# Counting edges in batches of two tiles, with the second block's one-hot rows ahead of the message products

## The diff under test

Batches hold two edge tiles instead of four, and there are two one-hot buffers instead of four, since the buffers are as many as the tiles of a batch. A block counts at least two batches. TensorE's first tile of a block starts the sums itself; the three opening products with zeros are gone, and one closing product of 128 columns is left of three. The messages and weighted sums have three buffers instead of two. VectorE makes three messages, masks block 0's logarithms, makes block 1's one-hot rows, works out the batch norm's constants, and only then runs the loop of products and low halves, with each product one step ahead of the low half.

```diff
-            BATCH = 4
+            BATCH = 2
             BATCHES = -(-(R + 1) // BATCH)
...
+            AHEAD = 3
...
-                msg = sb(ctx, "msg", [P, 2, D], F32)
-                both = sb(ctx, "both", [P, 2, WIDE], F32)
+                msg = sb(ctx, "msg", [P, AHEAD, D], F32)
+                both = sb(ctx, "both", [P, AHEAD, WIDE], F32)
...
-                        step(v.tensor_scalar(span[:, 2:3], span[:, 1:2], span[:, 0:1], 1.0, ALU.subtract, ALU.max))
+                        step(v.tensor_scalar(span[:, 2:3], span[:, 1:2], span[:, 0:1], 2.0, ALU.subtract, ALU.max))
...
                         def message(i):
                             v.wait_ge(x_in[i], 16)
-                            if i >= 2:
-                                v.wait_ge(prods, i - 1)
-                            v.tensor_scalar(msg[:, i % 2], x[:, i], 0.0, EPS_MSG, ALU.max, ALU.add).then_inc(msgs, 1)
+                            if i >= AHEAD:
+                                v.wait_ge(prods, i - AHEAD + 1)
+                            v.tensor_scalar(msg[:, i % AHEAD], x[:, i], 0.0, EPS_MSG, ALU.max, ALU.add).then_inc(msgs, 1)
...
-                        message(0)
-                        message(1)
+                        for i in range(AHEAD):
+                            message(i)
+                        mask_logs(0)
+                        one_hots(1)
+                        bn_work_out(v)
+                        product(0)
                         for i in range(T):
-                            product(i)
-                            if i + 2 < T:
-                                message(i + 2)
+                            if i + 1 < T:
+                                product(i + 1)
                             low(i)
-                        mask_logs(0)
-                        for b in range(1, T):
+                            if i + AHEAD < T:
+                                message(i + AHEAD)
+                        mask_logs(1)
+                        for b in range(2, T):
                             one_hots(b)
-                            if b >= 2:
-                                finish(b - 2)
-                            if b == 1:
-                                bn_work_out(v)
+                            finish(b - 2)
                             mask_logs(b)
...
                             if b:
                                 pe.wait_ge(logged, 2 * b)
-                            for a, z in CHUNKS:
-                                pe.matmul(ps[:, a:z], zeros[:], iota[:, a:z], start=True, stop=False,
-                                          skip_group_check=True)
-                            with pe.Fori(0, batches) as j:
+                            def batch(j, first):
                                 for k in range(BATCH):
                                     pe.wait_ge(hot_ready, (past + j) * BATCH + (k + 1))
                                     for a, z in CHUNKS:
-                                        mm = pe.matmul(ps[:, a:z], hot_dst[:, k], hot_src[:, k, a:z], start=False,
-                                                       stop=False, skip_group_check=True)
+                                        mm = pe.matmul(ps[:, a:z], hot_dst[:, k], hot_src[:, k, a:z],
+                                                       start=first and k == 0, stop=False, skip_group_check=True)
                                     mm.then_inc(hot_free, 1)
-                            for a, z in CHUNKS:
-                                mm = pe.matmul(ps[:, a:z], zeros[:], iota[:, a:z], start=False, stop=True,
-                                               skip_group_check=True)
+
+                            batch(0, True)
+                            with pe.Fori(1, batches) as j:
+                                batch(j, False)
+                            mm = pe.matmul(ps[:, 0:P], zeros[:], iota[:, 0:P], start=False, stop=True,
+                                           skip_group_check=True)
                             mm.then_inc(block_done, 1)
...
                         def weigh(i):
                             act.wait_ge(msgs, i + 1)
-                            if i >= 2:
-                                act.wait_ge(los, i - 1)
+                            if i >= AHEAD:
+                                act.wait_ge(los, i - AHEAD + 1)
...
-                        weigh(0)
-                        weigh(1)
+                        for i in range(AHEAD):
+                            weigh(i)
                         for i in range(T):
                             high(i)
-                            if i + 2 < T:
-                                weigh(i + 2)
+                            if i + AHEAD < T:
+                                weigh(i + AHEAD)
```

More of the change, by code:

```diff
@@ L274, in one_hots @@
                             first = v.value_load(table[0:1, b:b + 1], min_val=0, max_val=BATCHES - 1)
-                            batches = v.value_load(table[0:1, b + T:b + T + 1], min_val=1, max_val=BATCHES)
+                            batches = v.value_load(table[0:1, b + T:b + T + 1], min_val=2, max_val=BATCHES)
                             past = v.value_load(table[0:1, b + 2 * T:b + 2 * T + 1], min_val=0, max_val=T * BATCHES)
                             with v.Fori(0, batches) as j:
-                                t = ((first + j) * BATCH).with_bounds(min_val=0, max_val=BATCH * (BATCHES - 1))
+                                t = ((first + j) * BATCH).with_bounds(min_val=0, max_val=BATCH * BATCHES)
                                 for k in range(BATCH):
@@ L291, in message @@
                             v.wait_ge(x_in[i], 16)
-                            if i >= 2:
-                                v.wait_ge(prods, i - 1)
-                            v.tensor_scalar(msg[:, i % 2], x[:, i], 0.0, EPS_MSG, ALU.max, ALU.add).then_inc(msgs, 1)
+                            if i >= AHEAD:
+                                v.wait_ge(prods, i - AHEAD + 1)
+                            v.tensor_scalar(msg[:, i % AHEAD], x[:, i], 0.0, EPS_MSG, ALU.max, ALU.add).then_inc(msgs, 1)
                         def product(i):
                             v.wait_ge(exps, i + 1)
-                            v.scalar_tensor_tensor(out=both[:, i % 2, D:WIDE], in0=both[:, i % 2, 0:D],
-                                                   scalar=inv_peak[:], in1=msg[:, i % 2], op0=ALU.mult,
+                            v.scalar_tensor_tensor(out=both[:, i % AHEAD, D:WIDE], in0=both[:, i % AHEAD, 0:D],
+                                                   scalar=inv_peak[:], in1=msg[:, i % AHEAD], op0=ALU.mult,
                                                    op1=ALU.mult).then_inc(prods, 1)
@@ L303, in low @@
                             v.wait_ge(his, i + 1)
-                            v.tensor_tensor(lo[:, i], both[:, i % 2], hi[:, i], ALU.subtract).then_inc(los, 1)
+                            v.tensor_tensor(lo[:, i], both[:, i % AHEAD], hi[:, i], ALU.subtract).then_inc(los, 1)
                         def finish(i):
@@ L379, in count @@
                         def count(b):
-                            batches = pe.value_load(table[0:1, b + T:b + T + 1], min_val=1, max_val=BATCHES)
+                            batches = pe.value_load(table[0:1, b + T:b + T + 1], min_val=2, max_val=BATCHES)
                             past = pe.value_load(table[0:1, b + 2 * T:b + 2 * T + 1], min_val=0, max_val=T * BATCHES)
@@ L465, in weigh @@
                             act.wait_ge(msgs, i + 1)
-                            if i >= 2:
-                                act.wait_ge(los, i - 1)
-                            act.activation(both[:, i % 2, 0:D], msg[:, i % 2], ACT.Exp, bias=shift[:],
+                            if i >= AHEAD:
+                                act.wait_ge(los, i - AHEAD + 1)
+                            act.activation(both[:, i % AHEAD, 0:D], msg[:, i % AHEAD], ACT.Exp, bias=shift[:],
                                            scale=tcol[:]).then_inc(exps, 1)
@@ L472, in high @@
                             act.wait_ge(prods, i + 1)
-                            act.activation(hi[:, i], both[:, i % 2], ACT.Copy).then_inc(his, 1)
+                            act.activation(hi[:, i], both[:, i % AHEAD], ACT.Copy).then_inc(his, 1)
                         def save(i):
```

## The computation

```python
def _L0_gnn_ref(x, edge_index, batch, t, W1, b1, bn_gamma, bn_beta, bn_mean, bn_var, W2, b2):
    src, dst = (edge_index[0], edge_index[1])
    msg = jax.nn.relu(x[src]) + EPS_MSG
    alpha = segment_softmax(msg * t, dst, N)
    agg = jax.ops.segment_sum(msg * alpha, dst, num_segments=N)
    out = agg + x
    ...
x = _layernorm(x + _L0_gnn_ref(x, edge_index, ...), axis=-1)
```

## Where the time went without the edit

| what | value |
|---|---|
| median of 3 runs | 2797.34 us (2792.51 to 2803.57) |
| the profiled execution's own time | 2804.12 us |
| its span in the trace | 2802.2 us |
| busy share of the span: PE, PEld, DVE, ACT, POOL | 87%, 57%, 59%, 37%, 5% |
| 17.0 to 42.7 us (block 0): PE busy, DVE busy, granted clock | 17.06, 22.62 us, 0.88 |
| 42.7 to 90.3 us (message loop): PE, DVE, ACT busy, clock | 1.33, 35.33, 25.35 us, 0.50 |
| 90.3 to 105.0 us (block 1's count): PE, DVE busy, clock | 14.49, 14.04 us, 0.86 |
| 130 to 155 us (count and products): PE, DVE busy, clock | 25.00, 17.14 us, 1.00 |
| products of the count (line 391) | 612 in three per tile, 204 tiles |

### Profiler output for the unedited kernel

One profiled execution on the slowest core, in us unless ns is written; L12 is line 12 of the kernel. 1 busy time (PEld: TensorE's weight loads), 2 busy tenths in 40 slices (PEclk: granted clock), 3 DMA queues, 4 the chain that ended last, 5 costly groups with the idle time before them and its releaser, 6 DMA issues. The chain is left out here.

```text
span 2802.2 us, 41104 instructions
## 1 busy us (share of the span) xinstructions
PE 2430.3 (87%) x15637; PEld 1610.6 (57%) x15637; DVE 1645.9 (59%) x3100; ACT 1040.2 (37%) x1708; POOL 143.0 (5%) x106
## 2 busy tenths in 40 slices
PE   3799879795969799966996897997889979999988
PEld 1344434462434455534664566996866569998655
DVE  6776544435242677757326765864653358996367
ACT  3333310212221333332213334654543346775344
POOL 0000010100000000022420000000000000000000
PEclk7899989997979899987998998999899989999999
DMA  1111120303010300011005004532500046663031
GB/s 58 51 48 60 40 91 0 128 0 117 0 61 0 128 10 9 0 55 48 1 1 193 20 1 140 188 122 75 184 29 1 1 149 225 226 226 113 1 117 39
DMA packets 53883, 207.14 MB, mean 74 GB/s; under 512 B 6209, under 2 KB 8749, under 8 KB 53602
## 3 DMA queue, kind: packets, MB, share of 16 engines
q1 hardware_dynamic: 51634, 195.56, 19.7%
q0 software_dynamic: 2096, 9.47, 1.0%
HBM read 183.31 MB, written 21.70 MB: 73 GB/s over the span
## 5 line engine op out<-in xcount | busy, mean ns | idle before, releaser
L1495 PE MATMUL ps<-feat,t3a_pt_hi 128*128 128x128 f32 x1600 | 195.7, 278 | 0.0
L1495 PEld LDWEIGHTS ps<-feat,t3a_pt_hi 128*128 128x128 f32 x1600 | 189.1, 195 | 0.0
L391 PE MATMUL ps<-hot_src,hot_dst 128*128 128x512 f16 (+1 forms) x612 | 123.3, 353 | 46.9 <-DVE hot_src L283 46.9
L1297 PE MATMUL ps<-slots,t1a_pt_hi 128*128 (+1 forms) x400 | 152.2, 381 | 0.0
L1298 PE MATMUL ps<-slots,t1a_pt_hi 128*128 (+1 forms) x400 | 152.1, 380 | 0.0
L1299 PE MATMUL ps<-slots,t1a_pt_lo 128*128 (+1 forms) x400 | 152.1, 380 | 0.0
L1495 PE MATMUL ps<-feat,t2a_pt_hi 128*128 128x192 f32 x800 | 138.6, 329 | 0.0
L1536 ACT ACTIVATE t3a_pt_hi<-ps 128x512 f32<-128x512 f32 (+1 forms) x240 | 109.2, 527 | 61.6 <-PE ps L1476 60.9
L1495 PEld LDWEIGHTS ps<-feat,t2a_pt_hi 128*128 128x128 f32 x800 | 131.1, 192 | 0.1
L1559 DVE SCALAR_TENSOR_TENSOR t3a_logit<-t3a_s_row,t3a_d_most,t3a_s_row_fifth 128x1280 f32<-128x1280 f32 x80 | 123.8, 1547 | 2.2 <-PE ps L1476 1.4
L1251 ACT ACTIVATE t1a_pt_hi<-ps 128x640 f16<-128x640 f32 x80 | 52.1, 701 | 192.3 <-PE ps L1281 192.3
(11 more groups left out here) (423 smaller groups left out, 5866.8 us busy)
## 6 DMA issues: line engine op xcount, KB each, us to landing
t3a_logc<-bare_d SPq DMA_DIRECT2D x80, 640.0 KB, 3.9
t2a_logc<-logc_d SPq DMA_DIRECT2D x40, 640.0 KB, 3.9
t2b_logc<-logc_d SPq DMA_DIRECT2D x20, 640.0 KB, 4.9
bare_d<-logs SPq DMA_DIRECT2D x10, 640.0 KB, 2.9
logc_d<-logs SPq DMA_DIRECT2D x10, 640.0 KB, 4.4
logc<-logc_d SPq DMA_DIRECT2D x10, 640.0 KB, 12.2
t1b_logc<-logc_d SPq DMA_DIRECT2D x10, 640.0 KB, 5.0
t3b_logc<-bare_d SPq DMA_DIRECT2D x10, 640.0 KB, 5.0
```

The costliest lines, as they stand in the source:

```text
L391: mm = pe.matmul(ps[:, a:z], hot_dst[:, k], hot_src[:, k, a:z], start=False, stop=False, skip_group_check=True)
L1297: pe.matmul(into, pt_hi[:, r, k], h_hi(k, h, a, z), start=(k == 0), stop=False)
L1495: mm = pe.matmul(into, self.pt_hi[:, r, k], self.part_hi(k, h, a, z), start=first, stop=last)
```

## Timing with the edit

Change in run time: +0.85%.

| | before | after |
|---|---|---|
| median | 2797.47 us (4 runs, 2792.51 to 2803.57) | 2823.81 us (4 runs, 2821.02 to 2827.19) |
| ratio after / before | | 1.0085 (95% interval 1.0067 to 1.0103) |
| profiled execution, its span | 2804.12, 2802.2 us | 2821.02, 2818.7 us |
| the last sums of the stage are copied out at | 345.16 us | 371.50 us |
| products of the count, tiles | 612, 204 | 558, 186 |

A forecast was written before the change was run, and what follows sets the result against it. It took VectorE's serial order to bound the stage until products(0), and TensorE to be busy throughout from the third block on. Terms 16 + 3 + 4 - 1 + 2 = +24 us gave 2821 us, range 2805 to 2847.

The forecast's parts named there:

- round trip: One-hot buffers between VectorE and TensorE: 1.64 us hidden by four buffers, but with two 1.64 us a pair, 0.82 a tile.
- Counts of the third to tenth block: About 75 pairs on two buffers take 121 us, where 41 batches with zero products took about 105: +16 us.
- The way to the first products of the weighted messages: Stretch up to products(0), where VectorE's serial order sets the time: +3 and +4 us for two blocks, -1 for the loop.
- the rows of the first two blocks: Blocks one and two each start on a cold TensorE and add about 3 and 4 us to VectorE's path.
- the message loop: Three message buffers bring little: a round would take 4.8 us instead of 4.3, the last three overlap, about 1 us gained.
- The reason given: In the message loop ScalarE issues weigh(i+3), which waits for message(i+3), before high(i+1): 4.8 us a round instead of 4.3.
- counting the second block earlier: Ahead of the message loop: only moves VectorE's work; TensorE's 46.48 us wait becomes an idle stretch before products(0).
- First products starting on the low clock: At products(0), after TensorE's idle stretch: the start on the low clock costs +2 us.
- Fewer tiles and no zero products: In the counts: 186 tiles replace 204, opening and most closing zero products go; each set at most 0.59 us.
- The feared fall of the clock in the thinner counts: In the counts on TensorE: the clock could also fall, worse than the sum of +24 us; no size given.
- The rival: In the counts: handoffs hide, pairs run at VectorE's 1.25 us, about 2785 us; faster by over 0.5% given 0.05.

## Looking back

### Why the prediction was right

The main cause of the slowdown is the two one-hot buffers. With only the buffers cut from four to two in the kernel before, it took 2848.39 us against 2801.07 (ratio 1.0145), and the stage grew by 44.64 us. The prediction said that VectorE's rows and TensorE's products, which four buffers let run side by side, would be tied into a round trip of 0.76 us and 0.88 us, 1.64 us a pair; the trace after shows 0.77 and 0.89, 1.66 us. Both halves could be read before, from two places: TensorE starting from idle after VectorE's first row, and VectorE starting after it had waited for TensorE's first tile of a block.

The mechanism was right. The sum of +24 us came as close to the measured 26.3 as it did partly by luck, since its parts were off in both directions:

- Counts of the third to tenth block, forecast +16 us, from 105 to 121: they took 103.79 us before, zero products included, and 121.06 after, +17.3. The 121 is closer than its working: 75 pairs at 1.64 us make 123. The trace has 67 waits in 75 pairs, since the first pair of a block does not wait.
- The way to the first products of the weighted messages, forecast +3 and +4 us for the rows of the first two blocks and -1 for the message loop, together +6: it became 4.6 us longer (they start at 108.94 us instead of 104.35).
  - The rows took 15.6 us instead of 13.3 and 15.3 instead of 13.4, +2.3 and +2.0. Each block had 18 tiles and no longer 20; with two buffers and still 20 tiles, in the kernel before, the way to the first products grew by 8.0 us (104.35 to 112.30).
  - The message loop took 41.5 us instead of 42.9, from the first product to the last low half. The reason given, that ScalarE's exponential for a later tile waits for its message and stands ahead of the next high half, was tested by swapping the two: the round fell from 4.70 to 3.06 us, and the kernel took 2811.14 us instead of 2823.81.
  - One term the prediction put at nothing: it said that counting the second block earlier only moves VectorE's work. The batch norm's constants moved with it, from behind the second block's rows to ahead of the loop, where all wait for them: 2.5 us (64.95 to 67.42). In return the first products now follow VectorE's last low half at once, where they had begun some 1.2 us behind the second block's last row.
- First products starting on the low clock, forecast +2 us: they took 15.75 us (108.94 to 124.69) instead of 12.95, +2.8. The granted clock was 0.60 from 108.94 to 116 us and 1.00 from there on; before it was 1.00 throughout.
- Not forecast: +1.7 us for the last products of the stage (ScalarE's copy behind them waited 13.21 us, 11.52 in the traces of all other kernels here). In this one execution they ran on the low clock for a while, with starts 0.43 us apart from 357.22 to 359.78 us. Nothing in the runs ties this to the change.
- Fewer tiles and no zero products, counted inside the first point: on two buffers the smaller batches were worth 12.6 us between the traces, some 14.3 without those slow last products (18 tiles at the two-buffer pace of 0.83 us would be 15). Everything in the change apart from buffers and batch size made the kernel faster (ratio 0.9939; medians 2789.77 against 2801.07 us), and in the trace it is the missing zero products that do it: without them the eight counts took 95.61 us instead of 103.79.

The feared fall of the clock in the thinner counts did not come: the granted clock was 1.00 in all eight, one of them with TensorE busy 13.14 of 16.12 us. The rival, that the handoffs hide and VectorE's 1.25 us sets the pair, fell with the 1.66 us. A rival that came up later, that the turns of the shorter loop set the pace, fell too: on two buffers, loops of four tiles ran at 1.68 us a pair and of two at 1.66. What pairs of tiles would give with four buffers stays open: the one run that had both chose the buffer by register arithmetic, and its engines then idled some 0.33 us a pair without waiting for each other.

### What to carry to other kernels

When a buffer count is tied to a batch size, a smaller batch quietly takes buffers away. Add the two halves of a buffer's round trip, producer's start to consumer's start and back; divided by the number of buffers it must lie below the pace of the slower engine (1.64 / 4 = 0.41 us against 0.63 us of VectorE before, 0.82 after). By the same sum three buffers would have been enough here (1.64 / 3 = 0.55 us, an estimate; no run has three one-hot buffers). And look at whether the order of work on each engine lets a loop use its buffers: here a third message buffer with VectorE's new order left the round at 4.70 us, and one swap on ScalarE then gave 11 us.

### What the runs showed of the hardware

A buffer comes back later than the pace of products suggests. Before, the products of 512 columns started 0.21 to 0.22 us apart in a stream, and a tile of 1280 columns occupied TensorE for some 0.58 us (20 tiles in 11.57), but it gave its buffer back only 0.88 us after its start. The profile shows 379 ns for one product of 512 columns and 272 ns for one of 256; so the reading is that the handoff pays the latency of the last product and not its share of the pace. No run here separates that latency from the time that the signal takes between the engines. The Trainium skill, "TensorE: Matmul & The Clock Gate", section "Single matmul latency", gives (398 + N) / 2.4 ns at the full clock, which is 379 ns for 512 columns and 272.5 ns for 256. The trace has the same figures, but it models the ends of products, so that is no check of its own.

Register work in a short loop may not be free. With one remainder and a multiplication a pair, and operands addressed by register, VectorE idled 0.33 us a pair and TensorE 0.31 to 0.35 with no other engine to wait for. It is no fixed price: in that run's first block VectorE made pairs 1.44 us apart (28.45, 29.89, 31.34), 0.19 above its 1.25. In the kernel before, with four tiles a turn and no such arithmetic, VectorE's rows ran on 0.62 to 0.63 us apart across the turns (24.58 to 30.83 us). That it was the arithmetic and not the turn of a loop of two was not shown.
